# Routed experts run only for the tokens that chose them, from rows sorted by expert in device memory

## The chip, the cores and the metric

The kernel runs on one core of one Trainium2 chip. Its engines are TensorE (PE, with its weight loads shown as PEld), VectorE (DVE), ScalarE (ACT), GpSimd (POOL) and SyncE (SP, which issues the DMAs). The metric is the time of one execution in microseconds on the device, the median of three runs.

## What is computed

The reference is one adaLN transformer block with a mixture of experts, for 8 sequences of 256 tokens with 256 channels, in float32. Six modulation vectors per sequence come from `c`. Attention has 16 heads of 128. Its probabilities are summed over the queries of a head before they meet the values (`einsum('bhqk,bhkd->bhkd')`), so each key's value row is scaled by the sum of its column.

```python
h = layernorm(x) * (1 + ca) + sa
x = x + ga * attention(h, w_qkv, w_o)
h = layernorm(x) * (1 + cb) + sb
x = x + gb * ffn(h)

# ffn: 8 experts of 176 features, the 2 likeliest per token, and a shared one of 352
probs = softmax(xf @ gate_w.T)
weights, indices = top_k(probs, 2)
weights = weights / weights.sum(-1)
combine = einsum('tk,tke->te', weights, one_hot(indices, 8))
h = silu(einsum('td,edh->teh', xf, w_gate)) * einsum('td,edh->teh', xf, w_up)
out = einsum('teh,ehd,te->td', h, w_down, combine)
out += sigmoid(xf @ shgate_w) * (silu(xf @ shw_gate) * (xf @ shw_up)) @ shw_down
```

## The kernel before

Every product that must be accurate is made of three matmuls: each operand is split into a high part (rounded to the fast 32-bit matmul format) and the rest, and `three` (L472) issues high x high, high x low and low x high.

The attention stage goes over 8 batches `b` and, inside, 16 heads `h`; one pass of the body is a step. It is a software pipeline written out by hand: at step `h` PE makes queries and keys of head `h`, the scores of head `h-1`, the output projection of head `h-7` and the values of head `h-4` (the table `LAG`). DVE, ACT and POOL each have their own list in the same step, and every engine works its list in order. On DVE a step is: reciprocal of the row sums, `times_v`, `full_sum` (L1081), `row_max`, `split_qk` (L1057). On POOL: `half_sum` (L1369), `split_values` (L1381), `split_psum` (L1375). `full_sum` waits for POOL's half sum, and the scores of the next step wait for `split_qk`. The first layer norm of the next batch stands between DVE's stages at steps 8 to 10. Batches 1 to 6 are a hardware loop; the last is written out, with seven more steps behind it in which the pipeline drains.

The FFN stage computes all eight experts and the shared one for all tokens. It holds the tokens transposed, 512 to a tile (4 tiles), and goes over the 1,760 features in 14 blocks `j` of 128. A block takes 12 matmuls of 512 columns for gate and up, one that spreads the tokens' expert weights over the block's features (`spread_weights`, L666), and 6 for the way down. ACT makes the silu, DVE multiplies by up and by the spread weights, so a feature of an expert that a token did not choose is multiplied by zero. The first tile's blocks begin inside the drain (from `FFN_STEP`), while ACT and POOL still split the FFN weights; tiles 1 to 3 are a hardware loop. The second layer norm is made in groups of 512 tokens, the first in the last batch, the others within the first tile's blocks. Results are transposed back, added to `x1` and stored per tile.

Of the kernel before, what the change touches and what calls it, by code (L numbers as in the profile page):

```python
# [5 lines left out]
P = 128  # L27
ALU = mybir.AluOpType
# [12 lines left out]
def adaln_block(nc, x, w_qkv, w_o, gate_w, w_gate, w_up, w_down, shgate_w, shw_gate, shw_up,  # L41
                shw_down, cond, wmod, ident_in, spread_in, order_in, out):
    B, S, D = x.shape
    HD = w_o.shape[0]
    DH = P
# [3 lines left out]
    E, _, H = w_gate.shape  # L49
    HS = shw_gate.shape[1]  # L50
    NF = E * H + HS
    FT = -(-NF // P)
    FE = E * H // P
    NT = 512
    TILES = B * S // NT
    TPT = NT // P
    BPT = NT // S
    ROOT = float(DH) ** -0.25
    G = E + 1
    GP = G + G % 2  # L60
    UNITS = B * NH
    SLOTS = 4
    assert DC == 2 and TT == 2 and S == 256 and NH % 2 == 0 and FE * P == E * H
    rows_of = [min(P, NF - j * P) for j in range(FT)]

    ctx = ExitStack()
    with ctx:
        keep, early, late = ctx.enter_context(ExitStack()), ExitStack(), ExitStack()

        top = {}  # L70

        def sb(where, name, shape, dt=F32):
            n = 4
            for s in shape[1:]:
                n *= s
            start[name] = top.get(id(where), 0)
            top[id(where)] = start[name] + n
            return where.enter_context(nc.sbuf_tensor(name, shape, dt))

        start = {}  # L80

        def skip_to(where, name):

            n = start[name] - top.get(id(where), 0)
            assert n >= 0, name
            if n:
                sb(where, f"gap{len(start)}_before_{name}", [P, n // 4])
# [5 lines left out]
        ident = sb(keep, "ident", [P, P])  # L93
        mod = sb(keep, "mod", [P, 6, DC, B])
        x1 = sb(keep, "x1", [P, B * TT, D])

        staging = ExitStack()
        wraw = sb(staging, "wraw", [P, SLOTS, 4 * D])
        staging.close()
        xn2 = sb(keep, "xn2", [P, TPT, D])  # L100
        h2 = sb(keep, "h2", [P, DC, NT])
        h2_hi0 = sb(keep, "h2_hi0", [P, DC, NT], F32R)
        h2_lo0 = sb(keep, "h2_lo0", [P, DC, NT], F32R)
        assert SLOTS * 4 * D == (TPT * D) + 3 * DC * NT

        wq_hi = sb(early, "wq_hi", [P, NH, 3, DC, DH], F32R)
        wq_lo = sb(early, "wq_lo", [P, NH, 3, DC, DH], F32R)
        wo_hi = sb(early, "wo_hi", [P, NH, D], F32R)
        wo_lo = sb(early, "wo_lo", [P, NH, D], F32R)
        qk_hi = sb(early, "qk_hi", [P, 2, 2, S], F32R)  # L110
        qk_lo = sb(early, "qk_lo", [P, 2, 2, S], F32R)
        h_hi = sb(early, "h_hi", [P, DC, 2 * S], F32R)
        h_lo = sb(early, "h_lo", [P, DC, 2 * S], F32R)
        h_next = sb(early, "h_next", [P, DC, S])
        x_ln = sb(early, "x_ln", [P, TT, D])
        xn = sb(early, "xn", [P, TT, D])
        probs = sb(early, "probs", [P, 2, TT, S])
        psum_half = sb(early, "psum_half", [P, 2, S])
        psum = sb(early, "psum", [P, 2, S])
        psum_hi = sb(early, "psum_hi", [P, 2, S], F32R)  # L120
        psum_lo = sb(early, "psum_lo", [P, 2, S], F32R)
        x_res = sb(early, "x_res", [P, TT, D])
        ones = sb(early, "ones", [P, P], F32R)
        qsum = sb(early, "qsum", [P, 2, S])
        vals = sb(early, "vals", [P, 2, S])
        o_hi = sb(early, "o_hi", [P, 2, S], F32R)
# [1338 lines left out]
```

## Time and profile before

| | |
|---|---|
| median of 3 runs | 832.76 us (831.86 to 833.11) |
| the profiled execution's own time | 832.36 us |
| its span, first to last instruction | 830.5 us |
| PE, DVE, ACT, POOL busy | 798.9, 574.9, 434.7, 326.7 us |
| HBM read and written | 19.78 and 2.10 MB |

The span is what the trace shows; the time of the same execution is 1.9 us longer. Busy time of PE counts a matmul from its start to its modelled end, and matmuls overlap, so the share says whether PE ever waits, not how well it is filled.

### The profile page before, as it was taken

How to read it: one execution, taken by the hardware profiler on the slowest of the kernel's cores; microseconds unless marked ns; L12 is line 12 of the kernel's file. 1: busy time of each engine (PE TensorE's matmuls, PEld its weight loads, DVE VectorE, ACT ScalarE, POOL GpSimd, SP SyncE). 2: the span in 40 equal slices, each digit the busy share in tenths (PEclk: the TensorE clock that was granted, in tenths of full speed). 3: DMA queues.
4: the chain of work that ended last, by engine and by line, in shares of the span. 5: the costliest groups of instructions: out<-in, count | busy, mean ns of one | idle time of the engine just before them, and what ended most of it. 6: DMA issues, size and time to landing. Idle time of an engine off the chain costs nothing.

```text
span 830.5 us, 16404 instructions
## 1 busy us (share of the span) xinstructions
PE 798.9 (96%) x5396; PEld 714.3 (86%) x5396; DVE 574.9 (69%) x1245; ACT 434.7 (52%) x1246; POOL 326.7 (39%) x436
## 2 busy tenths in 40 slices
PE   5989999999999999999999999899999999999996
PEld 4878999999999999999999999666777777777774
DVE  4999688688688688688688877589474445445443
ACT  3767666666666666666666666646532222222221
POOL 3666555555555555555555544565500000000000
PEclk9999999999999999999999999999999999999998
DMA  8530000000000000000000004400000000000000
GB/s 253 160 111 15 2 2 26 0 0 25 0 0 25 0 0 25 0 0 25 0 0 13 1 2 144 137 2 0 1 1 26 0 1 25 0 0 0 25 0 25
DMA packets 29264, 22.32 MB, mean 27 GB/s; under 512 B 1706, under 2 KB 28699, under 8 KB 29229
## 3 DMA queue, kind: packets, MB, share of 16 engines
q1 hardware_dynamic: 29229, 21.88, 8.7%
q8 instruction: 18, 0.29, 0.2%
q14 instruction: 17, 0.14, 0.1%
HBM read 19.78 MB, written 2.10 MB: 26 GB/s over the span
## 4 chain that ended last, share of the span: by engine, by line
PE 86%; DVE 10%; issue 2%; ACT 1%; DMA 0%; POOL 0%; SPq 0%; DVEq 0%; ACTq 0%
PE bank L472 78%; PE bank L666 3%; PE bank L559 2%; PE bank L560 2%; DVE psum_half L1073 1%; DVE psum L1081 1%; DVE smax L1063 1%; DVE qk_lo L1057 1%; PE bank L490 1%; DVE wo_lo L953 1%; PE bank L721 1%; DMA x<-in_L_wmod 0%; DVE vals L1089 0%; PE bank L504 0%; DVE fu L1295 0%
## 5 line engine op out<-in xcount | busy, mean ns | idle before, releaser
L472 PE MATMUL bank<-h_hi,wq_hi 128*128 (+1 forms) x768 | 219.8, 286 | 4.5 <-DVE h_lo L953 4.5
L472 PE MATMUL bank<-h_hi,wq_lo 128*128 (+1 forms) x768 | 218.1, 284 | 0.0
L472 PE MATMUL bank<-h_lo,wq_hi 128*128 (+1 forms) x768 | 218.1, 284 | 0.0
L472 PEld LDWEIGHTS bank<-h_hi,wq_hi 128*128 128x128 f32 x768 | 148.3, 193 | 5.0 <-POOL wq_lo L1361 4.8
L1375 POOL TENSOR_TENSOR psum_lo<-psum,psum_hi 128x256 fp32r<-128x256 f32 x128 | 94.9, 741 | 137.1 <-ACT psum_hi L776 137.1
L472 PEld LDWEIGHTS bank<-h_hi,wq_lo 128*128 128x128 f32 x768 | 148.3, 193 | 0.0
L472 PEld LDWEIGHTS bank<-h_lo,wq_hi 128*128 128x128 f32 x768 | 148.2, 193 | 0.0
L776 ACT ACTIVATE qsum<-bank 128x256 f32<-128x256 f32 x128 | 48.9, 382 | 142.8 <-PE bank L560 142.8
L795 ACT ACTIVATE probs<-bank,smax 128x256 f32<-128x256 f32 x256 | 118.1, 470 | 0.0
L1081 DVE SCALAR_TENSOR_TENSOR psum<-probs,rinv,psum_half 128x256 f32<-128x256 f32 x128 | 104.5, 816 | 14.2 <-POOL psum_half L1369 13.2
L1063 DVE TENSOR_REDUCE smax<-bank 128x2 f32<-128x512 f32 x128 | 88.0, 688 | 27.7 <-PE bank L472 26.1
L1381 POOL TENSOR_TENSOR o_lo<-vals,o_hi 128x256 fp32r<-128x256 f32 x128 | 95.1, 743 | 28.9 <-ACT o_hi L776 28.2
L1089 DVE TENSOR_TENSOR vals<-bank,qsum 128x256 f32<-128x256 f32 x128 | 54.0, 422 | 63.8 <-ACT qsum L776 63.2
L1295 DVE TENSOR_TENSOR fu<-fs,bank 128x512 f32<-128x512 f32 (+1 forms) x56 | 38.5, 687 | 84.3 <-PE bank L472 81.2
L1369 POOL TENSOR_TENSOR psum_half<-probs,rinv 128x256 f32<-128x256 f32 x115 | 70.8, 616 | 63.5 <-DVE rinv L1067 62.5
L776 ACT ACTIVATE f_hi<-fu 128x512 fp32r<-128x512 f32 (+1 forms) x56 | 35.3, 631 | 108.7 <-DVE fu L1298 108.7
L1057 DVE SCALAR_TENSOR_TENSOR qk_lo<-bank,qk_hi 128x512 fp32r<-128x512 f32 x128 | 87.0, 680 | 3.0 <-ACT qk_hi L787 2.9
L787 ACT ACTIVATE qk_hi<-bank 128x512 fp32r<-128x512 f32 x128 | 77.0, 601 | 9.6 <-PE bank L472 9.6
L472 PE MATMUL bank<-qk_hi 128*128 128x256 f32 x256 | 74.0, 289 | 7.9 <-DVE qk_lo L1057 7.8
L472 PE MATMUL bank<-o_hi,wo_hi 128*128 128x256 f32 x256 | 72.7, 284 | 0.8 <-POOL o_lo L1381 0.8
L472 PE MATMUL bank<-o_hi,wo_lo 128*128 128x256 f32 x256 | 72.4, 283 | 0.0
L472 PE MATMUL bank<-o_lo,wo_hi 128*128 128x256 f32 x256 | 72.4, 283 | 0.0
(191 smaller groups left out, 1833.6 us busy)
## 6 DMA issues: line engine op xcount, KB each, us to landing
wraw<-in_L_attn_w_qkv SPq DMA_DIRECT2D x48, 128.0 KB, 2.6
x_ln<-in_L_attn_x SPq DMA_DIRECT2D x8, 256.0 KB, 3.1
wraw<-in_L_attn_w_o SPq DMA_DIRECT2D x16, 128.0 KB, 2.8
x_res<-in_L_attn_x SPq DMA_DIRECT2D x8, 256.0 KB, 2.7
out<-xn SPq DMA_DIRECT2D x4, 512.0 KB, 2.8
graw<-in_L_ffn_w_gate SPq DMA_DIRECT2D x2, 704.0 KB, 5.5
uraw<-in_L_ffn_w_up SPq DMA_DIRECT2D x2, 704.0 KB, 5.2
draw<-in_L_ffn_w_down SPq DMA_DIRECT2D x1, 1408.0 KB, 6.1
```

The costliest lines, as they stand in the source:

```text
L472: mm = nc.tensor.matmul(dst, lhs[k][i], rhs[k][j], start=start and k == 0 and m == 0, stop=stop and k == n - 1 and m == 2, skip_group_chec ...
L776: return nc.scalar.activation(dst, src, ACT.Copy)
L787: nc.scalar.activation(qk_hi[:, g % 2], qk_ps[g % 2], ACT.Copy, scale=ROOT).then_inc(qk_hi_done, 1)
L795: e = nc.scalar.activation(probs[:, r, t, :], s_ps[r][:, t, :], ACT.Exp, bias=smax[:, r, t:t + 1], scale=1.0, accum_out=rsum[:, r, t:t + 1])
L1057: nc.vector.scalar_tensor_tensor(qk_lo[:, g % 2], qk_ps[g % 2], ROOT, f32(qk_hi[:, g % 2]), ALU.mult, ALU.subtract).then_inc(qk_lo_done, 1)
L1063: nc.vector.tensor_reduce(smax[:, r, :], s_ps[r], AX_X, ALU.max, negate=True).then_inc(smax_done, 1)
L1081: nc.vector.scalar_tensor_tensor(psum[:, r, :], probs[:, r, 1, :], rinv[:, r, 1:2], psum_half[:, r, :], ALU.mult, ALU.add).then_inc(psum_d ...
L1089: nc.vector.tensor_tensor(vals[:, r, :], v_ps[r][:, 0, :], qsum[:, r, :], ALU.mult).then_inc(vals_done, 1)
L1295: nc.vector.tensor_tensor(fu[0:n, r, :], fs[0:n, :], bank[1][0:n, :], ALU.mult).then_inc(fu_done, 1)
L1369: nc.gpsimd.tensor_tensor(psum_half[:, r, :], probs[:, r, 0, :], rinv[:, r, 0:1].to_broadcast([P, S]), ALU.mult).then_inc(half_done, 1)
L1375: nc.gpsimd.tensor_tensor(psum_lo[:, r, :], psum[:, r, :], f32(psum_hi[:, r, :]), ALU.subtract).then_inc(psum_lo_done, 1)
L1381: nc.gpsimd.tensor_tensor(o_lo[:, r, :], vals[:, r, :], f32(o_hi[:, r, :]), ALU.subtract).then_inc(o_lo_done, 1)
```

## The change

The FFN no longer runs every expert on every token. Each token row that has been through the second norm is written to a device table `xs`, once for each of its two experts, at a row number counted up within that expert (`rows_for`). The table has 2,048 rows per expert and is cleared by eight DMAs during attention (`clear_rows`). A list of 39 blocks of 128 rows, each of one expert, is made on the chip (`list_blocks`): 17 full blocks from the first 12 token tiles, and 22 from all tiles with what is left. 39 covers any choice of experts. For each block, SP loads its 128 rows by a row number held in a register, PE reads the expert's number into a register and picks that expert's weights with it. The result of a block goes to a second table `ys`; at the end POOL gathers each token's two rows from it by a list of row numbers, and DVE adds them with their weights to the shared expert's result.

The unit of work is now an item of 128 rows: 16 shared items (`s`, one per token tile) and 39 routed ones (`r`), in the order 3 shared, 17 routed, 2 shared, 22 routed, 11 shared. Tokens are the stationary operand and weights the moving one: 352 columns for gate and up (two such products for a shared item), 256 on the way down. `iteration(i)` on PE transposes the rows of item i+1, makes gate and up of item i, transposes the features of item i-1 and makes the way down of item i-2; ACT and DVE follow the same numbering. The second layer norm, its modulation (two operations on POOL), the tokens' transposes and the gate logits move into the attention loop, one batch at a time: the norm of batch b-1 at steps 13 to 15 of batch b, the rest of it at steps 0 to 2 of batch b+1. The choice of experts for the first six batches, the row numbers and the first list stand in the last batch, on DVE; 32 scatters are issued by POOL, the first 20 at steps 9, 10, 15 and among the draining steps (`SCATTER_STEPS`). The last batch's tokens are chosen, placed and scattered during items 1 to 18. `SUM_AT` puts the sum of token tile t at iteration 50 + t.

```diff
+    FIRST = -(-(2 * NT0 * P - E * (P - 1)) // P)
+    BLOCKS = (2 * NT * P + E * (P - 1)) // P
+    SECOND = BLOCKS - FIRST
...
+    LEAD, MID = 3, 2
+    items = [("s", t) for t in range(LEAD)] + [("r", j) for j in range(FIRST)]
+    items += [("s", t) for t in range(LEAD, LEAD + MID)] + [("r", j) for j in range(FIRST, BLOCKS)]
+    items += [("s", t) for t in range(LEAD + MID, NT)]
...
+        SCATTER_STEPS = {9: 1, 10: 1, 15: 2, NH: 2, NH + 1: 2, NH + 2: 2, NH + 3: 3, NH + 4: 3, NH + 5: 4}
...
+        SUM_AT = {of_block[BLOCKS - 1] + 7 + t: t for t in range(NT)}
...
+            def clear_rows(e):
+                sp.dma_start(xs_v[e],
+                             zeros[:].unsqueeze(1).to_broadcast([P, 2 * CAP // P, P])).then_inc(xs_clear, 16)
...
+            def load_rows(j):
+                if j == 0:
...
+                if j >= RING:
+                    sp.wait_ge(xT_made, of_block[j - RING] + 1)
+                r = nc.sync.value_load(block_row[0:1, j:j + 1], min_val=0, max_val=E * CAP - P)
+                sp.dma_start(xg[:, j % RING, :], xs[bass.ds(r, P), :]).then_inc(xg_in[j % RING], 16)
+
+            def store_rows(j):
+                sp.wait_ge(down_out, of_block[j] + 1)
+                sp.dma_start(ys[j * P:(j + 1) * P, :], y_ring[:, j % Y_RING, :]).then_inc(ys_out[j % Y_RING], 16)
...
-            def spread_weights(t, j):
-
-                f = slice(j * P, j * P + rows_of[j])
-                weights = combT0[:] if isinstance(t, int) else combT[:, bass.ds(t * NT, NT)]
-                nc.tensor.matmul(bank[2][0:rows_of[j], :], spread[:, f], weights,
-                                 start=True, stop=True).then_inc(c_made, 1)
...
+            def products(dst, lhs, rhs):
+
+                for k, ((l_hi, l_lo), (r_hi, r_lo)) in enumerate(zip(lhs, rhs)):
+                    nc.tensor.matmul(dst, l_hi, r_hi, start=k == 0, stop=False)
+                    nc.tensor.matmul(dst, l_hi, r_lo, start=False, stop=False)
+                    mm = nc.tensor.matmul(dst, l_lo, r_hi, start=False, stop=k == len(lhs) - 1)
+                return mm
...
+            def item_tokens(i):
...
+                for c in range(DC):
+                    mm = nc.tensor.transpose(xT_ps[:, c, :], src[:, c * P:(c + 1) * P], ident[:])
...
+                    experts[n] = nc.tensor.value_load(block_e[0:1, n:n + 1], min_val=0, max_val=E - 1)
...
+                    q = bass.ds(experts[n], 1)
+                    mm = products(gu_ps[i % 2][0][:, 0:H2], tokens_,
+                                  [(eg_hi[:, q, c, :], eg_lo[:, q, c, :]) for c in range(DC)])
...
+                    mm = nc.tensor.transpose(fT_ps[0:m, k, :], feat[:, i % 2, at_:at_ + m], ident[:])
...
+            def iteration(i):
+                if i + 1 < NI:
+                    item_tokens(i + 1)
+                if 0 <= i < NI:
+                    item_features(i)
+                if 0 <= i - 1 < NI:
+                    item_turned(i - 1)
+                if 0 <= i - 2 < NI:
+                    item_down(i - 2)
...
+            def add_products(t):
...
+                link(sum_chain, stt(y1[:, t, :], y1[:, t, :], weight[:, 0, t:t + 1], hrow[:, t, :], ALU.mult, ALU.add))
+                link(sum_chain, stt(y1[:, t, :], y2[:, t, :], weight[:, 1, t:t + 1], y1[:, t, :], ALU.mult, ALU.add))
+                link(sum_chain, tt(y1[:, t, :], y1[:, t, :], gb_rows[:, t // TT, :], ALU.mult))
+                tt(x1[:, t, :], x1[:, t, :], y1[:, t, :], ALU.add).then_inc(x2_done, 1)
...
+            def modulate2(b):
...
+                nc.gpsimd.tensor_tensor(tokens[:], tokens[:], wide(1), ALU.mult).then_inc(h2_mul, 1)
+                pool.wait_ge(h2_mul, b + 1)
+                nc.gpsimd.tensor_tensor(tokens[:], tokens[:], wide(0), ALU.add).then_inc(h2_done, 1)
...
-            def rows2_lo(g):
-                pool.wait_ge(h2_hi_done, g)
-                hi, low = rows_parts(g)
-                nc.gpsimd.tensor_tensor(low[:], h2[:], f32(hi[:]), ALU.subtract).then_inc(h2_lo_done, 1)
...
+            def scatter(n):
...
+                nc.gpsimd.indirect_dma_start(
+                    out=xs, out_offset=bass.IndirectOffsetOnAxis(ap=row_i[:, k, t:t + 1], axis=0),
+                    in_=hrow[:, t, :], in_offset=None, bounds_check=E * CAP - 1,
+                    oob_is_err=False).then_inc(row_dma[t], 16)
...
+            def gather(t, k):
+                if t == 0 and k == 0:
+                    pool.wait_ge(out_rows_ready, 1)
+                    for r in range(Y_RING):
+                        pool.wait_ge(ys_out[r], 16 * len(range(r, BLOCKS, Y_RING)))
+                nc.gpsimd.indirect_dma_start(
+                    out=(y1, y2)[k][:, t, :], out_offset=None, in_=ys,
+                    in_offset=bass.IndirectOffsetOnAxis(ap=out_row[:, k, t:t + 1], axis=0),
+                    bounds_check=BLOCKS * P - 1, oob_is_err=False).then_inc(row_dma[t], 16)
...
+            sent = 0
+            for k in range(NH + LAG["split"]):
+                step(B - 1, k) if k < NH else step(B, k - NH)
+                for e in EG_STEPS.get(k - 1, ()):
+                    if e < EG_POOL:
+                        gate_up_lo(e)
+                for n in range(sent, sent + SCATTER_STEPS.get(k, 0)):
+                    scatter(n)
+                sent += SCATTER_STEPS.get(k, 0)
+            for n in range(sent, 2 * NT):
+                scatter(n)
+            for t in range(NT):
+                for k in range(2):
+                    gather(t, k)
```

What a stretch of PE's list in the FFN stage holds before: the end of one block of 128 features, gate and up, the spread of the weights, the way down. Names: `g`, `u`, `d` are the gate, up and down weights, `f` the features, `h` the tokens.

```order
L472 MATMUL bank<-h_lo,u_hi 128x512
L666 MATMUL bank<-combT,spread 128x512
L472 MATMUL bank<-f_hi,d_hi 128x512 [waits f_lo_done]
L472 MATMUL bank<-f_hi,d_lo 128x512
L472 MATMUL bank<-f_lo,d_hi 128x512
L472 MATMUL bank<-f_hi,d_hi 128x512
L472 MATMUL bank<-f_hi,d_lo 128x512
L472 MATMUL bank<-f_lo,d_hi 128x512
```

And now, the first part of one iteration among routed items: the transposes of the next item's rows, the register load for it, then gate and up of this item. `xg` are the loaded rows, `eg` the experts' gate and up weights, `xT` the transposed rows.

```order
L697 MATMUL bank<-ident,xg 128x128 [waits xT_lo_done,xg_in4]
L697 MATMUL bank<-ident,xg 128x128
L702 TENSOR_LOAD block_e
L702 ISA x2
L678 ISA [waits feat_done,xT_lo_done]
L678 MATMUL bank<-eg_hi,xT_hi 128x352
L679 REGISTER_ALU
L679 MATMUL bank<-eg_lo,xT_hi 128x352
L680 MATMUL bank<-eg_hi,xT_lo 128x352
L678 ISA
L678 MATMUL bank<-eg_hi,xT_hi 128x352
L679 REGISTER_ALU
```

Matmuls of 512 columns with fixed weights have become matmuls of 352 and 256; a load into a register (`TENSOR_LOAD`) and register instructions (`ISA`, `REGISTER_ALU`) stand between the transposes and the matmuls.

POOL's list in the draining steps before, with value splits among weight splits:

```order
L1407 TENSOR_TENSOR u_lo<-uraw,u_hi 128x2x128
L1381 TENSOR_TENSOR o_lo<-vals,o_hi 128x256 [waits o_hi_done]
L1413 TENSOR_TENSOR d_lo<-draw,d_hi 128x256 [waits d_hi_done] x2
L1406 TENSOR_TENSOR g_lo<-graw,g_hi 128x2x128 [waits gu_hi_done]
L1407 TENSOR_TENSOR u_lo<-uraw,u_hi 128x2x128
L1381 TENSOR_TENSOR o_lo<-vals,o_hi 128x256 [waits o_hi_done]
L1413 TENSOR_TENSOR d_lo<-draw,d_hi 128x256 [waits d_hi_done]
```

And now, in the same steps to the end of the value splits and the first gather (`DMA xs` is a scatter, `DMA y` a gather):

```order
L1491 TENSOR_TENSOR probs<-probs,rinv 128x256 [waits rinv_done]
L1503 TENSOR_TENSOR o_lo<-vals,o_hi 128x256 [waits o_hi_done]
L1497 TENSOR_TENSOR psum_lo<-psum,psum_hi 128x256 [waits psum_hi_done]
L1550 DMA xs<-hrow,row_i 16384x256 x2
L1503 TENSOR_TENSOR o_lo<-vals,o_hi 128x256 [waits o_hi_done]
L1550 DMA xs<-hrow,row_i 16384x256 x3
L1503 TENSOR_TENSOR o_lo<-vals,o_hi 128x256 [waits o_hi_done]
L1550 DMA xs<-hrow,row_i 16384x256 x3
L1503 TENSOR_TENSOR o_lo<-vals,o_hi 128x256 [waits o_hi_done]
L1550 DMA xs<-hrow,row_i 16384x256 x8
L1550 DMA xs<-hrow,row_i 16384x256 [waits hrow_done,rows_ready]
```

The weight splits have left these steps, and two or three scatters now stand in front of each value split. Of the 32 gathers, the first waits for every block's store.

## Rows read from the trace of the kernel before

**Rows 1.** The page, parts 1 and 2: busy time of each engine; PE's granted clock.

```profile
PE 798.9 (96%) x5396; PEld 714.3 (86%) x5396; DVE 574.9 (69%) x1245; ACT 434.7 (52%) x1246; POOL 326.7 (39%) x436
...
PEclk9999999999999999999999999999999999999998
```

**Rows 2.** The page, part 4: the chain that ended last, by engine.

```profile
PE 86%; DVE 10%; issue 2%; ACT 1%; DMA 0%; POOL 0%; SPq 0%; DVEq 0%; ACTq 0%
```

**Rows 3.** Windows: length, busy us (instructions) by engine, granted clock, DMA share, GB/s.

```profile
0.00:20.00 20.00, 9.81 (x49) 9.38 (x49) 9.99 (x30) 6.55 (x11) 5.90 (x8) 1.00 0.81 255
...
200.00:300.00 100.00, 100.00 (x837) 100.00 (x836) 76.27 (x160) 63.38 (x208) 53.73 (x78) 1.00 0.02 5
...
530.00:540.00 10.00, 7.86 (x47) 6.25 (x45) 1.79 (x4) 7.21 (x15) 6.23 (x9) 1.00 0.41 145
...
720.00:760.00 40.00, 40.00 (x159) 28.47 (x158) 18.59 (x29) 10.08 (x17) 0.00 (x0) 1.00 0.00 0
```

**Rows 4.** Timeline, PE in FFN: start, duration (us), engine, line, operation.

```profile
808.97 0.39 PE L472 MATMUL bank<-f_hi,d_lo 128*128 128x512 f32 x1
...
809.20 0.40 PE L472 MATMUL bank<-f_lo,d_hi 128*128 128x512 f32 x1
...
813.77 0.39 PE L472 MATMUL bank<-f_hi,d_lo 128*128 128x512 f32 x1
```

**Rows 5.** Timeline, PE in the attention loop, around four transposes.

```profile
308.74 0.60 PE L517 MATMUL bank<-ident,yT 128*128 128x128 f32 x4
309.10 0.36 PE L472 MATMUL bank<-h_hi,wq_hi 128*128 x1
309.30 0.28 PE L472 MATMUL bank<-h_hi,wq_lo 128*128 x1
309.42 0.28 PE L472 MATMUL bank<-h_lo,wq_hi 128*128 x1
```

**Rows 6.** Groups by line: busy us, mean ns of one, idle before them.

```profile
L1381 POOL TENSOR_TENSOR o_lo<-vals,o_hi 128x256 fp32r<-128x256 f32 x128 | 95.1, 743 | 28.9 <-ACT o_hi L776 28.2
...
L1089 DVE TENSOR_TENSOR vals<-bank,qsum 128x256 f32<-128x256 f32 x128 | 54.0, 422 | 63.8 <-ACT qsum L776 63.2
...
L1361 POOL TENSOR_TENSOR wq_lo<-wraw,wq_hi 128x768 fp32r<-128x768 f32 x16 | 29.5, 1846 | 19.1 <-ACT wo_hi L776 19.1
...
L666 PEld LDWEIGHTS bank<-combT,spread 18*128 18x128 f32 (+1 forms) x56 | 10.1, 180 | 22.0 <-issue 22.0
...
L490 PE MATMUL bank<-x 128*128 128x8 f32 x48 | 7.4, 284 | 2.9 <-DMA x<-in_L_wmod 2.9
...
L1218 DVE TENSOR_TENSOR rest_small<-rest_small 128x96 f32<-128x96 f32 x2 | 0.5, 258 | 0.1
```

**Rows 7.** Timeline of one attention step, DVE, POOL and PE.

```profile
269.47 0.68 DVE L1057 SCALAR_TENSOR_TENSOR qk_lo<-bank,qk_hi 128x512 fp32r<-128x512 f32 x1
...
270.38 0.62 POOL L1369 TENSOR_TENSOR psum_half<-probs,rinv 128x256 f32<-128x256 f32 x1 [0.41 <-DVE rinv L1067]
...
271.30 1.03 DVE L1081 SCALAR_TENSOR_TENSOR psum<-probs,rinv,psum_half 128x256 f32<-128x256 f32 x1
...
271.78 0.28 PE L472 MATMUL bank<-qk_hi 128*128 128x256 f32 x1
```

**Rows 8.** Timeline, DVE in a step where POOL is idle beside it.

```profile
302.77 0.47 DVE L1081 SCALAR_TENSOR_TENSOR psum<-probs,rinv,psum_half 128x256 f32<-128x256 f32 x1
```

**Rows 9.** Timeline, PE at the seam: last queries and keys, last projection.

```profile
519.77 0.28 PE L472 MATMUL bank<-h_lo,wq_hi 128*128 128x256 f32 x1
...
546.51 0.28 PE L472 MATMUL bank<-o_lo,wo_hi 128*128 128x256 f32 x1
```

**Rows 10.** DMA issues: line, queue, count, KB each, median us to landing.

```profile
wraw<-in_L_attn_w_qkv SPq DMA_DIRECT2D x48, 128.0 KB, 2.6
```

**Rows 11.** Timeline of SP's queue.

```profile
504.56 1.40 SPq L444 DMA_DIRECT2D graw<-in_L_ffn_shw_gate  x1
```

**Rows 12.** Timeline, SP at the end.

```profile
827.35 0.37 SPq L461 DMA_DIRECT2D out<-xn  x1
```

More of the change, by code:

```diff
@@ L75, in sb @@
                 n *= s
[L76 to L87, printed above, removed]
+            assert off % 32 == 0 and BASE + off + n <= 229368, name
+            return nc.alloc_sbuf_tensor_at(name, shape, dt, offset=BASE + off)
@@ L586, in step @@
                     x_transposes(b + 1)
-                if h == STEP_YT and not (isinstance(b, int) and b == 0):
+                if h == STEP_YT and some(b, 1):
                     y_transposes(b - 1)
             x_transposes(0)
-            for h in range(NH):
-                step(0, h)
-            with pe.Fori(1, B - 1) as b:
+            for b in range(2):
                 for h in range(NH):
                     step(b, h)
-            tra, trb = (bank[i][:].rearrange("p (c s) -> p c s", c=2) for i in (5, 6))
@@ L715, in out_transposes @@
[L715 to L723 removed]
+            with pe.Fori(2, B - 1) as b:
+                for h in range(NH):
+                    step(b, h)
@@ new lines, in iteration @@
+            def iteration(i):
[7 more added lines that the diff above has]
+                    item_down(i - 2)
+            for k in range(LAG["wo"]):
+                step(B, k)
+                if k == 1:
+                    token_transposes(B - 2)
+                if k == 3:
+                    logits(B - 2)
+                if NH + k >= K_FIRST:
+                    iteration(NH + k - K_FIRST - 1)
@@ L769, in _ @@
+            y_transposes(B - 1)
+            for i in range(LAST_YT, NI + 2):
+                iteration(i)
+                if i == TOKENS7_AT:
+                    token_transposes(B - 1)
+                if i == LOGITS7_AT:
+                    logits(B - 1)
+                if i == RANK_AT:
+                    ranks(1)
         @block.scalar
@@ new lines, in iteration @@
+            def iteration(i):
+                if i + 1 < NI:
+                    item_tokens(i + 1)
+                between(i, 0)
+                if 0 <= i < NI:
+                    item_product(i)
+                between(i, 1)
+                if 0 <= i - 1 < NI:
+                    item_turned(i - 1)
+                between(i, 2)
+                if i in SUM_AT:
+                    add_products(SUM_AT[i])
+            for k in range(LAG["wo"]):
+                if k < LAG["split"]:
+                    step(B, k)
+                weights_at(NH + k)
+                if NH + k >= K_FIRST:
+                    iteration(NH + k - K_FIRST - 1)
@@ L1454 @@
-    arrays["spread"] = spread.reshape(2 * (experts + 1), -1)
-    ranks = np.arange(experts, 0, -1, dtype=np.float32)
-    arrays["order"] = np.tile(ranks, (P, 1))
-    nc = bacc.Bacc("TRN2", target_bir_lowering=False, num_devices=1)
-    args = [nc.dram_tensor(f"in_{n}", a.shape, mybir.dt.from_np(a.dtype), kind="ExternalInput").ap()
-            for n, a in arrays.items()]
-    out = nc.dram_tensor("out", arrays["L0_attn_x"].shape, F32, kind="ExternalOutput").ap()
-    adaln_block(nc, *args, out)
@@ L1464 @@
+    out = nc.dram_tensor("out", a["L0_attn_x"].shape, F32, kind="ExternalOutput").ap()
+    adaln_block(nc, *args, *scratch, out)
+    r = run_bass_kernel_spmd(nc, [{f"in_{n}": v for n, v in arrays.items()}], core_ids=[0])
     return r.results[0]["out"]
```

1471 lines of the change are left out of this document (806 added, 665 removed).

## The prediction

> **What bounds the kernel now.** The page first: PE is busy 96% of the span and its granted clock stays at full speed, 2.4 GHz, until the last slice [rows 1]. The chain that ended last agrees: 86% of it is PE, 10% DVE, 0% DMA [rows 2]. Then the windows, since a mean over two stages says little about either. In the attention stage (200 to 300 us) PE is busy for all of the 100 us beside DVE at 76, ACT at 63 and POOL at 54; in the FFN stage (720 to 760) for all of 40 us beside DVE at 19, ACT at 10, POOL at 0; at the seam between them (530 to 540) for 7.9 of 10 [rows 3]. So both stages are PE's, and what counts in either is the distance from one matmul to the next, not the duration that a group prints, because matmuls overlap. 256 columns come every 0.12 us (309.30 to 309.42) [rows 5], 512 columns every 0.23 us (808.97 to 809.20) [rows 4]; in between, 352 columns should come every 0.16 us (0.12 + 0.11 x 96/256). In FFN one block of 128 features for 512 tokens recurs every 4.80 us (808.97 to 813.77) [rows 4]: 19 matmuls, and 14 blocks x 4 tiles of them, 269 us. The attention stage ends, for PE, with the last queries and keys at 519.9 [rows 9].
>
> The sum is made on the profiled execution: span 830.5, own time 832.36, so 1.9 us lie outside the span. The median of the runs, 832.76, is 0.4 above it.
>
> **Part 1, the attention stage.** Its matmuls stay. Added on PE for six pairs of tiles: four transposes of the tokens, and four logit matmuls. Four transposes take 0.44 us beyond the two matmuls that follow (308.74 to 309.42 less 2 x 0.12) [rows 5], and a matmul of few columns 0.15 us (7.4 us over 48) [rows 6], so 6 x 1.06 = 6.3 us; about 2 us net of the logits, transposes and gate work that the last batch loses (8 transposes, 6 matmuls of 512 columns, some small ones: about 3.3), and about 1.2 for the 14 rank matmuls: **+4**. The second layer norm moves into the loop on DVE, at steps 13 to 15. The same instructions already stand there for the first norm at steps 8 to 10, in a stage where PE never idles [rows 3], so I charge nothing; if that cover fails it is part of the second rival below. POOL gets two tensor operations of 128x512 at step 0: between 0.74 us for 256 and 1.85 for 768 [rows 6], 1.3 each, 2.6 us ahead of the half sum. Behind the half sum stand, in DVE's order, the sum, the row maximum and the split of queries and keys. The half sum ends at 271.00 and DVE takes it up at 271.30; the split ends at 270.15 and PE wants it at 271.78 [rows 7], 1.6 us of room. POOL's own gap before the half sum eats 0.4 and DVE's 0.3 more; 2.6 - 0.4 - 0.3 - 1.6 leaves 0.3 a batch: **+2** (0, and 15 if there were no room at all).
>
> In the last batch DVE also chooses experts (23 operations of 96 elements at 0.26 [rows 6], 5.9 us), places rows (7, 1.8), lists blocks (17, 4.6) and splits shared and expert weights (2,880 elements a partition at 0.42 us for 256 [rows 6], 4.8): 17 us in 13 steps, where DVE has 0.91 us free per step of 3.84 (23.7 of 100 us) [rows 3], 11.9. That leaves 5; POOL's five splits of 704 elements at some 1.7, two of them in one step with 1.8 us free, add about 3: **+8** (0 to 20). The last queries and keys end at 519.9 + 14 = 534.
>
> **Part 2, the seam.** From step 15 on, where the last queries and keys are made, POOL issues indirect DMAs ahead of its last value split: 2, 2, 2, 2, 3, 3, 14 in all, and both operations on the tokens of the seventh batch. What one occupies of POOL, **p**, no row shows: POOL issues no DMA before. Bounds: the bytes at the 255 GB/s of the first 20 us [rows 3], 128 KB, 0.5 us; or the whole time from issue to landing of a 128 KB transfer, 2.6 [rows 10]. I take the issue of a transfer in many small pieces on SP, 1.4 us [rows 11], rounded to 1.3, as the nearest kind of work. The Trainium skill's "DMA: Bandwidth & Descriptors", section "Anatomy of one DMA", puts about 2.0 us plus bytes at 436 GB/s on a DMA from GpSimd, most of it completion; if POOL had to sit through that, p would be 2.3 and the whole sum 804, which no row here shows. POOL's own work over these steps is four rounds of 0.62 + 0.74 + 0.74, three of 0.74, and 2.6: 13.2 us [rows 6, 7]. So the seam is 13.2 + 14 p = 31.4, against 26.6 before, from 519.9 to the last projection at 546.5 [rows 9], which had FFN work in it. POOL is in order, so each value split waits for the scatters ahead of it, and PE's projection for the split. The first item starts at 534 + 31.4 = **565**.
>
> **Part 3, the items.** Removed: 269 us of FFN blocks with their expert mask (L666). Added, a routed block: 2 + 2 transposes (0.1 each with the change-over, 0.5), 6 matmuls of 352 columns (0.97), 6 of 256 (0.72): 2.19 us. A shared tile: 2 + 3 transposes (0.6), 12 of 352 (1.94), 9 of 256 (1.08): 3.62. ACT has four operations an item and DVE three, of about 0.4 [rows 6], so they fit under PE with room, and every buffer is free a whole iteration ahead. New in PE's order is the load of the expert's number into a register after each routed block's transposes: one load and three register instructions ahead of the next matmul, and seven more among the matmuls. It costs 0 if PE's order runs ahead, up to the 1.4 us that SP's own order takes for a DMA [rows 11]; the nearest row is PE's idle time put down to issue before the matmul whose address hangs on the loop's register, 22.0 over 56, 0.39 [rows 6]. The Trainium skill's "DMA: Bandwidth & Descriptors", section "Latency and other measured facts", has a floor of about 0.6 us for such a load; by it the items would take 8 us more and the sum would be 766. With 0.39: 39 x 2.58 + 16 x 3.62 = 101 + 58 = **159** (144 to 198). DVE's second round (norm, choice, lists) is some 20 us in iterations 1 to 18; each has about 1.3 us free beside three operations of 0.42, but some parts are 2 to 3 us long, so I add **6**. The first routed block wants 24 scatters landed: four of them after the seam (4 p), landing 2.6 [rows 10], SP's register load and issue (1.3), loading 2.6, less two shared tiles, 7.2: 4 p - 0.7 = **4.5**. PE ends at 565.4 + 169.5 = 735.
>
> **Part 4, the tail.** Gathers start when the last routed block is stored: before PE's last 11 iterations (nine shared tiles at 3.62 and two short ones, 35 us), and storing takes 2.7. They end 32 p later plus a landing: 735 - 35 + 2.7 + 32 p + 2.6 = 747 at p = 1.3. DVE sums one tile per iteration from iteration 50, so nine are left when PE ends; each is four operations of 128x256 at 0.42 to 0.47 [rows 6, 8] with three waits between them: 2.0 us (3.0 if POOL's traffic slows DVE as it does at 271.30, 1.03 us) [rows 7]. 9 x 2.0 = 18: **753**. The last rows go out as now, 3.2 us from issue to the span's end (827.35 to 830.5) [rows 12]: 756, and 1.9 outside: **758 us**.
>
> **Rivals.** *Indirect DMAs at the landing price*, p = 2.6: the seam grows by 18.2, the first block's wait by 5.2, and the gathers end 53.5 us behind PE, with one sum behind them, 55.5 for 18: 758 + 18.2 + 5.2 + 37.5 = 819. For it: POOL has never issued a DMA in this trace; against: on SP a transfer holds the queue for less than it takes to land, 1.4 us in the long row shown [rows 11] beside 2.6 [rows 10]. *DVE or POOL becomes the bound of the loop*: the norm's 4.8 us a batch (four operations at 0.42, twelve small ones at 0.26 [rows 6]) and POOL's 2.6 come out in full in six batches, 44 us instead of 2: 800. Against it speaks the first norm, which costs PE nothing. *No new wait bites* (p at 0.5, hidden register loads, nothing lost in the last batch or to DVE's second round): 758 - 14 - 15 - 8 - 6 = 715. *On the other side*: the same p decides. Beyond 1.43 each us of p costs 14 + 4 + 32 = 50 us; from 819 at 2.6 it takes another 0.27, so **from p = 2.9 the kernel is slower** than 832.4; at 3.2 it takes 849. *PE's clock falls* to 1.2 GHz in the items' gaps: 2.19 and 3.62 double, +143 us, 901. Against it: in 530 to 540 PE was busy 7.9 of 10 us and the clock stayed at 1.00 [rows 3]; items should keep it busier. *The routing does not cut the work*: 39 blocks are fixed by the code, so there is no way to this one.
>
> **How the numbers follow.** Forecast, 730 to 785: 0.56. Less waiting, 690 to 730: 0.17. Landing price, 785 to 830: 0.13. Loop bound: 0.06. Slower by p: 0.05; by the clock: 0.03. A measurement of this kernel tells about 0.2% from no change. Faster: 0.56 + 0.17 + 0.13 + 0.05 = 0.91 (a hundredth of the loop case ends within 0.2%); slower 0.08. For 8 in 10 I leave out the upper part of the landing case, half of the loop case, both slower ones and the lowest tail, which is the sum without new waits: 715 to 810.
>
> **What would show each step right or wrong.** PE's last queries and keys at about 534 and its first shared item at about 565; POOL's spacing between two gathers (p), which moves the seam, the first routed block and the tail together; the distance between routed items, 2.6 us, with idle time put down to issue after the register load; granted clock 1.00 in the items; DVE's sums back to back after PE's last matmul, about 18 us of them. A gather spacing over 2 us, or idle PE in the loop behind the half sum, would make the prediction wrong upward; gathers that land long before DVE wants them with sums much shorter than 2 us, downward.

## The result, and the profile after

| | before | after |
|---|---|---|
| median of the runs compared | 832.31 us (4 runs) | 769.79 us (766.66 to 770.18, 4 runs) |
| ratio, 95% interval | | 0.9243 [0.9215, 0.9271] |
| the profiled execution: time, span | 832.36, 830.5 us | 769.67, 767.9 us |

The change is faster, and the time lies within the forecast range, 12 us above the forecast of 758. The page's first and second part and its chain, for the changed kernel, answer to [rows 1, 2]:

```profile
PE 692.2 (90%) x5372; PEld 677.3 (88%) x5372; DVE 562.2 (73%) x1412; ACT 436.5 (57%) x1328; POOL 380.9 (50%) x474
...
PEclk9999999999999999999999999978956899999995
...
PE 72%; DVE 15%; POOL 5%; issue 5%; DMA 1%; ACT 1%; SPq 0%; DVEq 0%; POOLq 0%; ACTq 0%
```

PE has 107 us less to do and is still nine tenths busy, but the chain has moved: PE fell from 86% to 72%, DVE and POOL stand in it with 15 and 5, and the clock has a hole at two thirds of the span. The windows, with the columns of [rows 3], say where:

```profile
200.00:300.00 100.00, 100.00 (x838) 100.00 (x837) 77.55 (x187) 63.73 (x207) 57.62 (x80) 1.00 0.11 32
...
490.00:500.00 10.00, 7.74 (x52) 7.33 (x51) 8.40 (x26) 3.96 (x14) 4.97 (x8) 0.85 0.25 80
500.00:510.00 10.00, 10.00 (x58) 10.00 (x58) 4.51 (x13) 4.50 (x13) 2.45 (x4) 0.64 0.18 49
...
570.00:580.00 10.00, 4.32 (x18) 3.62 (x18) 4.65 (x7) 2.55 (x6) 8.42 (x9) 0.50 0.22 87
...
630.00:640.00 10.00, 7.52 (x49) 6.00 (x48) 8.79 (x36) 3.96 (x13) 5.99 (x6) 1.00 0.38 132
...
660.00:700.00 40.00, 40.00 (x295) 38.21 (x293) 20.44 (x55) 22.75 (x72) 0.00 (x0) 1.00 0.32 100
```

The attention loop is as full as it was. The last batch (490 to 510) has waits and then 58 matmuls in 10 us where 86 fit. At the seam (570 to 580) PE is busy for 4.3 us of 10 at half the clock, beside a POOL at 8.4. The routed items at the end of their stretch are PE's alone again. PE's marks, from its timeline: the last queries and keys, the last projection, the first shared item's features, the first routed block's transposes and the last matmul, which answer to [rows 9]:

```profile
539.22 0.28 PE L493 MATMUL bank<-h_lo,wq_hi 128*128 128x256 f32 x1
...
580.24 0.41 PE L493 MATMUL bank<-o_lo,wo_hi 128*128 128x256 f32 x1
...
580.74 0.64 PE L678 MATMUL bank<-sg_hi,xT_hi 128*128 128x352 f32 x1
...
593.86 0.69 PE L697 MATMUL bank<-ident,xg 128*128 128x128 f32 x2 [3.58 <-DMA xg<-xs]
...
746.80 0.28 PE L680 MATMUL bank<-sd_hi,fT_lo 96*128 96x256 f32 x1
```

POOL's timeline from step 15 on, with what it waited for in brackets. L1491 is the half sum, L1497 the split of the summed probabilities, L1550 a scatter, L1503 a value split, L1560 a gather:

```profile
542.12 0.62 POOL L1491 TENSOR_TENSOR probs<-probs,rinv 128x256 f32<-128x256 f32 x1
...
544.88 0.73 POOL L1497 TENSOR_TENSOR psum_lo<-psum,psum_hi 128x256 fp32r<-128x256 f32 x1 [1.45 <-ACT psum_hi L794]
545.76 1.48 POOL L1550 DMA_INDIRECT xs<-hrow,row_i  x1
547.55 0.97 POOL L1550 DMA_INDIRECT xs<-hrow,row_i  x1 [0.31 <-issue]
...
550.72 1.40 POOL L1497 TENSOR_TENSOR psum_lo<-psum,psum_hi 128x256 fp32r<-128x256 f32 x1 [0.88 <-ACT psum_hi L794]
...
578.22 0.74 POOL L1503 TENSOR_TENSOR o_lo<-vals,o_hi 128x256 fp32r<-128x256 f32 x1
...
588.34 0.97 POOL L1550 DMA_INDIRECT xs<-hrow,row_i  x1 [0.30 <-issue]
...
714.61 1.05 POOL L1560 DMA_INDIRECT y<-ys,out_row  x1 [72.11 <-DMA ys<-y_ring]
715.96 1.02 POOL L1560 DMA_INDIRECT y<-ys,out_row  x1 [0.30 <-issue]
...
756.33 1.13 POOL L1560 DMA_INDIRECT y<-ys,out_row  x1 [0.30 <-issue]
```

An indirect DMA occupies POOL for about 1.0 us, and 0.30 pass before the next: 32 gathers take 41.72 us from first to last, 1.35 each with some long ones. The chain that ended last passes through POOL from the last batch to the first routed block, and behind it no longer, but through PE, ACT and DVE. Its pieces at the seam (start, length, what):

```profile
577.23 0.97 POOL xs L1550
578.22 0.74 POOL o_lo L1503
579.12 1.26 POOL xs L1550
...
587.06 0.97 POOL xs L1550
588.34 2.39 DMA xs<-hrow,row_i
...
591.80 2.02 DMA xg<-xs
```

And the end, DVE's timeline: the first of the sums that run back to back, the next one, and the last operation:

```profile
745.50 0.47 DVE L1434 SCALAR_TENSOR_TENSOR y<-y,weight,hrow 128x256 f32<-128x256 f32 x1
...
747.34 0.48 DVE L1434 SCALAR_TENSOR_TENSOR y<-y,weight,hrow 128x256 f32<-128x256 f32 x1
...
765.33 0.42 DVE L1437 TENSOR_TENSOR x<-x,y 128x256 f32<-128x256 f32 x1
```

Eleven sums of 1.84 us follow each other without waiting for a gather: the last gather is issued at 756.33 and lands at 759.24, and its tile's sum begins only at 763.84.

### The profile page after: what moved, and what is told of

It reads as the page before. It is cut to its first block, busy times and chain, and to the rows that moved or that the text cites. A ratio compares the mean times of both kernels' runs of the same rounds, so it can differ in the third digit from the quotient of the medians.

```text
span 767.9 us, 17435 instructions
## 1 busy us (share of the span) xinstructions
PE 692.2 (90%) x5372; PEld 677.3 (88%) x5372; DVE 562.2 (73%) x1412; ACT 436.5 (57%) x1328; POOL 380.9 (50%) x474
## 4 chain that ended last, share of the span: by engine, by line
PE 72%; DVE 15%; POOL 5%; issue 5%; DMA 1%; ACT 1%; SPq 0%; DVEq 0%; POOLq 0%; ACTq 0%
PE bank L493 50%; PE bank L678 5%; PE bank L680 4%; PE bank L679 4%; POOL xs L1550 2%; PE bank L735 2%; PE bank L626 2%; PE bank L627 2%; DVE probs L1122 2%; DVE psum L1129 2%; DVE smax L1113 1%; PE bank L697 1%; DVE qk_lo L1107 1%; POOL probs L1491 1%; DVE y L1435 1%
## 5 line engine op out<-in xcount | busy, mean ns | idle before, releaser
L493 PE MATMUL bank<-h_hi,wq_hi 128*128 (+1 forms) x768 | 222.8, 290 | 3.0 <-DVE h_lo L979 3.0
L1497 POOL TENSOR_TENSOR psum_lo<-psum,psum_hi 128x256 fp32r<-128x256 f32 x128 | 96.2, 752 | 140.3 <-ACT psum_hi L794 140.3
L493 PEld LDWEIGHTS bank<-h_hi,wq_lo 128*128 128x128 f32 x768 | 150.5, 196 | 0.0
L493 PEld LDWEIGHTS bank<-h_lo,wq_hi 128*128 128x128 f32 x768 | 150.4, 196 | 0.0
L1129 DVE SCALAR_TENSOR_TENSOR psum<-probs,rinv 128x256 f32<-128x256 f32 x128 | 96.1, 750 | 30.4 <-POOL probs L1491 29.3
L1503 POOL TENSOR_TENSOR o_lo<-vals,o_hi 128x256 fp32r<-128x256 f32 x128 | 95.0, 742 | 24.3 <-ACT o_hi L794 24.2
L1491 POOL TENSOR_TENSOR probs<-probs,rinv 128x256 f32<-128x256 f32 x115 | 70.8, 616 | 59.6 <-DVE rinv L1117 58.5
L794 ACT ACTIVATE psum_hi<-psum 128x256 fp32r<-128x256 f32 x128 | 53.9, 421 | 71.8 <-DVE psum L1129 71.2
L493 PE MATMUL bank<-o_hi,wo_hi 128*128 128x256 f32 x256 | 75.0, 293 | 15.7 <-POOL o_lo L1503 13.6
L1560 POOL DMA_INDIRECT y<-ys,out_row x32 | 33.4, 1044 | 81.6 <-DMA ys<-y_ring 72.1
```

The source lines that it names most:

```text
L493: mm = nc.tensor.matmul(dst, lhs[k][i], rhs[k][j], start=start and k == 0 and m == 0, stop=stop and k == n - 1 and m == 2, skip_group_chec ...
L794: return nc.scalar.activation(dst, src, ACT.Copy)
L1129: nc.vector.scalar_tensor_tensor(psum[:, r, :], probs[:, r, 1, :], rinv[:, r, 1:2], probs[:, r, 0, :], ALU.mult, ALU.add).then_inc(psum_do ...
L1491: nc.gpsimd.tensor_tensor(probs[:, r, 0, :], probs[:, r, 0, :], rinv[:, r, 0:1].to_broadcast([P, S]), ALU.mult).then_inc(half_done, 1)
L1497: nc.gpsimd.tensor_tensor(psum_lo[:, r, :], psum[:, r, :], f32(psum_hi[:, r, :]), ALU.subtract).then_inc(psum_lo_done, 1)
L1503: nc.gpsimd.tensor_tensor(o_lo[:, r, :], vals[:, r, :], f32(o_hi[:, r, :]), ALU.subtract).then_inc(o_lo_done, 1)
```

## The experiments

Two theories at the start. **POOL's chain**: 24 scatters, the routed blocks, 32 gathers and the sums set the time, and PE's shared items and projections only fill in. **PE's path**: the time is PE's, lengthened by what it waits for, so that a wait taken away comes back in the time. All kernels are the changed one with the edit shown, and ratios are to the same kernel before, with 95% intervals.

**Last batch thinned (e1).** What DVE does beside attention in the last batch, apart from the row numbers and its splits of expert weights, is spread or moved into the draining steps (with a call for the list in their loop):

```diff
-        CHOICE_STEPS = {3: (0,), 5: (1, 2), 6: (3, 4)}
-        EXP_STEP = 4
+        CHOICE_STEPS = {3: (0,), 4: (1,), 5: (2,), 6: (3,), 7: (4,)}
+        EXP_STEP = 3
-        LIST_STEPS = {9: (0,), 10: (1,)}
-        SHARED_STEPS = {8: 0, 9: 1}
+        LIST_STEPS = {NH: (0,), NH + 1: (1,)}
+        SHARED_STEPS = {NH: 0, NH + 1: 1}
```

> The last attention batch keeps only what the scatters need on DVE: the choice of experts spread over steps 3 to 7 in five parts, the first list of blocks and both shared weight splits moved into the draining steps. Theory (DVE's extra work in the last batch makes PE wait 2.2 and 2.9 us, and each wait is followed by 6 to 10 us at the lower clock, a matmul each 0.21 us for 0.12): PE's last queries and keys move from 539.2 to about 531, the clock in 490 to 530 stays near 1.00, and the time falls by 6 to 8 us, to 762. Rival (the delay comes from POOL's weight splits or the rank matmuls): last queries and keys at 537 or later, time 768 to 771.

760.65 us, ratio 0.9147 [0.9134, 0.9159], 8 us under the changed kernel by the ratios. The window that held 58 matmuls holds 86:

```profile
500.00:510.00 10.00, 10.00 (x86) 10.00 (x86) 6.83 (x18) 5.67 (x17) 5.95 (x9) 1.00 0.31 92
```

The last queries and keys end at 529.39 for 539.22, the wait at step 7 is 0.92 us for 2.16, and the one at step 12 is gone. What DVE had been given in the last batch was the cause, partly through the clock. The moved work was not free: from the last queries and keys to the last projection it is 43.0 us here, 41.0 in the changed kernel and 41.7 to 42.0 in e4, e7 and e8. The clock alone is seen in executions whose program is the changed kernel's up to the last queries and keys: e7 and e8 below, with the same choice of experts in the same steps, reach them at 534.13 and 535.38, e4 at 536.25. The window of e7:

```profile
500.00:510.00 10.00, 10.00 (x86) 10.00 (x85) 8.00 (x25) 7.49 (x19) 4.23 (x6) 1.00 0.28 88
```

So 3 to 5 us of the profiled execution's delay come with a longer spell at 1.2 GHz, which follows the wait of 2.16 us in one execution and not in another; the rest is in the main the waits themselves.

**Scatters behind the value splits (e2).**

```diff
-        SCATTER_STEPS = {9: 1, 10: 1, 15: 2, NH: 2, NH + 1: 2, NH + 2: 2, NH + 3: 3, NH + 4: 3, NH + 5: 4}
+        SCATTER_STEPS = {9: 1, 10: 1}
```

> The 20 scatters that stood in step 15 and among the draining value splits are issued behind the last value split, nothing else is changed. Theory (POOL's order, not PE, carries the path: scatters, routed blocks, gathers): PE's last projection moves from 580 to about 562, but the 22 scatters behind the split take 22 x 1.28 = 28 us, so the first routed block starts at about 592 as before, and the time stays within 4 us of 769.8. Rival (the value splits behind the scatters are the loss, so the seam's 18 us come back): 752.

772.74 us, 0.9293 [0.9278, 0.9307], some 4 us slower than the changed kernel by the ratios. The last projection comes at 563.99 for 580.24, and nothing is gained: PE then stands still for the rows of the first routed block, which arrive 1 us later than in the changed kernel.

```profile
594.93 0.48 PE L697 MATMUL bank<-ident,xg 128*128 128x128 f32 x1 [23.36 <-DMA xg<-xs]
```

Here the last queries and keys came at 534.75, so the executions to compare with are those of e4, e7 and e8. There the last of the first 24 scatters is issued between 584.04 and 586.34, here at 589.40: POOL waits 9.3 us for ACT and DVE from the last queries and keys on (5.0 in the changed kernel), in which scatters among the value splits would have stood.

**Late scatters, eight shared tiles ahead (e3).** As e2, with `LEAD` 8 for 3.

> As the late scatters, and eight shared tiles instead of three ahead of the first routed block (six instead of eleven behind the last). Theory (shared tiles fill the time of the scatters, and the last batch's norm and choice, which stand behind the items in DVE's order, are done before the first routed block): first routed block at about 594, 39 routed at 2.2 and 2 shared at 3.5 without gaps to 687, gathers 43 us to 730, one or two sums behind them: 740 (733 to 750). Rival (the first routed block sets the end, whatever PE does before it, and the second round still costs 7 us in the routed items): 765 to 770.

765.51 us, 0.9206 [0.9192, 0.9220]: the rival's figure, and 25 us above what I expected. The first routed block started where I had it, at 595.92. Two things were wrong in my expectation. The second round of norm and choice hangs on iteration numbers, and eight more shared tiles do not take it out of the routed items: its rows were scattered from 621.43 on, 26 us behind the first routed block, and PE's transposes for the last block came at 700.87, as in the changed kernel (700.78). And PE's last matmul moved from 746.80 to 729.10 without use, since the gathers, 714.61 to 756.50, stayed where they were. That settles the two theories for the tail: 18 us of PE were worth some 3 us by the ratios.

**Sums three iterations earlier (e4).**

```diff
-        SUM_AT = {of_block[BLOCKS - 1] + 7 + t: t for t in range(NT)}
+        SUM_AT = {of_block[BLOCKS - 1] + 4 + t: t for t in range(NT)}
```

> The sum of token tile t stands at iteration 47 + t instead of 50 + t in DVE's order, nothing else is changed. Theory (eleven sums of 1.83 us back to back behind PE's last matmul set the end; the last gather is issued at 756.3 and lands some 2 us later, before DVE wants it at 763.8): three sums fewer in the tail, 5.5 us, of which the gathers let 4.4 through: 765.4. Rival (gathers set the end already): 769 to 771.

763.69 us, 0.9179 [0.9162, 0.9196], with gathers at the same times (last at 756.23) and the last sum at 760.85 instead of 765.33: 4.5 us in the traces, 5.3 by the ratios. DVE's sums, not the gathers, ended the changed kernel; behind this edit the gathers do.

**POOL's chain shortened (e5).** e1 and e4 together, and all eight gate and up splits on DVE in the drain, so that POOL has time for a scatter in each step:

```diff
+        EG_STEPS = {NH: (0,), NH + 1: (1,), NH + 2: (2, 3), NH + 3: (4, 5), NH + 4: (6, 7)}
+        ED_STEPS = {NH + 3: (0,), NH + 4: (1, 2), NH + 5: (3, 4, 5, 6, 7)}
+        EG_POOL = 0
+        SCATTER_STEPS = {9: 1, 10: 1, 11: 1, 12: 1, 13: 1, 14: 1, 15: 2, NH: 2, NH + 1: 2, NH + 2: 2, NH + 3: 2, NH + 4: 2}
```

> The thinned last batch and the early sums together, and the experts' gate and up splits taken off POOL: all eight on DVE in the draining steps, so that POOL issues one scatter in each of steps 9 to 14, two in step 15, ten among five draining steps and only six behind the last value split. Theory (the end is set by POOL's chain: 24 scatters, routed blocks, 32 gathers): four scatters of 1.28 us fewer between step 15 and the first routed block, which starts at about 581 for 586 in the thinned kernel; gathers end at 743; sums and store 7 us behind the last gather as in the run with early sums: span 749, time 751 (747 to 755). Rival (the gain of the early sums and that of the thinned batch overlap, or DVE's eight splits of some 0.9 us delay the draining steps by as much): 757 to 761.

748.62 us, 0.9000 [0.8981, 0.9018]. The last of the 24 scatters is issued at 571.67 (588.34 in the changed kernel, 580.51 in e1), the first routed block starts at 578.53, the last gather goes out at 739.46. The gains add up: by the ratios 8 us are e1's, 5 e4's and 7 come on top with the shorter chain.

**Row numbers for the gathers later (e6), and in small pieces (e9).** e5, with

```diff
-        OUT_ROWS_AT = {(17, 1): 0, (18, 1): 1}
+        OUT_ROWS_AT = {(26, 1): 0, (29, 1): 1}
```

and in e9 the same operations in five parts at 26, 28, 30, 32 and 34.

> As the run before it, and the rows for the gathers (4.6 us of DVE) are worked out in iterations 26 and 29 instead of 17 and 18, where PE waited 1.21 and 0.90 us for DVE's split features. Theory (DVE's second round is what holds the routed items at 2.6 us instead of 2.2 until it is over): 2 us less than the run before it. Rival (the wait moves on to those iterations, or the second list's rows bind there): the same time.

> As e5_pool_chain, and the rows for the gathers are worked out in five pieces of 0.6 to 1.1 us in iterations 26, 28, 30, 32 and 34 instead of two of 2 and 2.6 us (in 17 and 18, or in 26 and 29, where PE waited 1.15 and 1.36 us for them just as well). Theory (a piece of work on DVE delays PE by what it exceeds DVE's free time in one item, about 1 us in 2.2): those two waits go, 2 us less than e5_pool_chain, 746 to 747, no PE wait over 0.3 us behind iteration 20. Rival (any work added to DVE there delays PE by its length): the same time, five waits.

750.17 us, 0.9023 [0.9005, 0.9041], and 749.71 us, 0.9008 [0.8993, 0.9024]: neither differs from e5. The waits of PE between 640 and 662, where the moved work stands (total, times, longest), e6 first, then e9:

```profile
PE bank L735 <- DVE fT_lo L979: 2.5, 2, 1.4
```

```profile
PE bank L735 <- DVE fT_lo L979: 0.2, 1, 0.2
```

In e6 the two waits moved along with the work, and four items there are 3.8 us longer in all than at 2.2 us each. In e9 they are gone from the list, and yet the stretch from the first to the last routed block takes 106.3 us (577.97 to 684.31) for 105.9 in e5: eight items in a row that hold a piece or stand next to one are 2.4 to 2.7 us apart instead of 2.2, 2.7 us in all, so the 2.5 us gained where the work had been (7.47 for 9.97 across the two shared items) are spent again. The rival's time came, its five waits did not, and its price is too high: 4.6 us of work on DVE cost 2.7. My reading of a free microsecond an item was wrong. That each engine's part of a routed item follows another's, so that DVE's idle time is no room for more work, fits this but is not shown.

**A scatter in front of POOL's wait (e10).** e9, with the first scatter of each step from 15 on ahead of `split_psum` instead of behind it.

> As e9_small_pieces, and from step 15 on the first scatter of a step stands ahead of POOL's split of the summed probabilities, where POOL waits 0.88 us for ACT in each of five steps, instead of behind it. Theory (POOL's chain from step 15 to the last scatter sets the first routed block): 0.88 us less for each of four or five steps, some 3.5 us less than e9_small_pieces: 743. Rival (the split stands 0.4 us later in each step, and PE's values wait for it, so the steps keep their length): the same time.

748.12 us, 0.8999 [0.8984, 0.9015], not told apart from e5 or e9. In the traces the first routed block starts 1.9 us earlier than in e9 (576.10 for 577.97) and the span is 2.0 shorter; half of what I expected. In one step POOL then waits 3.01 us for DVE's reciprocal.

**What an indirect DMA's time goes by (e7).** The gathers take half the rows (`y1[0:64, t, :]`) for tiles 0 to 7 and half the elements, 128 of each row, for tiles 8 to 15; the sums are cut to the same parts.

> A measurement of the disputed cost by itself: the gathers of token tiles 0 to 7 take 64 rows instead of 128, those of tiles 8 to 15 take 128 rows of 128 elements (512 B) instead of 256; the sums are cut to the same parts, so the output leaves out half of each tile's routed and shared sum. Theory (POOL's time for an indirect DMA goes by its rows): spacing 1.3 us falls to about 0.8 for 64 rows and stays 1.3 for short rows. Rivals: by bytes (0.8 for both), or a fixed price (1.3 for both).

One execution, 761.55 us; its sums are shorter too and its last batch went faster, so the time says nothing of the gathers. Two gathers of 64 rows, and two of 128 short rows, on POOL's timeline:

```profile
717.04 0.94 POOL L1565 DMA_INDIRECT y<-ys,out_row  x1 [0.31 <-issue]
718.29 0.94 POOL L1565 DMA_INDIRECT y<-ys,out_row  x1 [0.30 <-issue]
...
743.03 1.00 POOL L1565 DMA_INDIRECT y<-ys,out_row  x1 [0.30 <-issue]
744.34 1.06 POOL L1565 DMA_INDIRECT y<-ys,out_row  x1 [0.30 <-issue]
```

1.25 and 1.31 us, for 1.31 in the median of the changed kernel: half the rows save a twentieth, half the bytes nothing. Within these sizes it is a price for each instruction. Fewer instructions were not tried.

**Fixed experts (e8).**

```diff
-                    experts[n] = nc.tensor.value_load(block_e[0:1, n:n + 1], min_val=0, max_val=E - 1)
+                    experts[n] = n % E
```

> PE takes the weights of expert n mod 8 for routed block n instead of a number loaded into a register, so the 39 loads and the register instructions on PE are gone (and the output has wrong experts). Forecast's price (0.39 us for each block): 15 us less where PE sets the pace, up to the 3 or 4 us that the gathers let through in the tail: routed items 0.39 us apart less, 755 to 766. Rival (PE's order runs ahead of its matmuls and hides the load): items 2.2 us apart as now, time 767 to 771.

763.45 us, 0.9183 [0.9160, 0.9206]. The groups of the two transposes of each routed block, from 661 on (duration; first and last start), the changed kernel's first, then this one's:

```profile
L697 PE MATMUL bank<-ident,xg x38: 270/272/276, 661.2 to 700.9; 128*128 128x128 f32 x38
```

```profile
L697 PE MATMUL bank<-ident,xg x32: 270/272/275, 661.3 to 693.2; 128*128 128x128 f32 x32
```

Nineteen blocks stand 39.6 us from first to last (less 0.1 from the first to the second transpose of a pair), 2.20 apart; here sixteen take 31.8, 2.12 apart. The load costs 0.08 us a block there, 3 us in all. From the first routed block to the last it is 102.4 us (590.70 to 693.11) for 106.9, 0.12 a block, with what PE waits for beside it and a clock of 0.83 for 0.66 in 590 to 600; e1, e4 and e7, with the load, take 107 to 108. Another 3.2 us of this run's gain lie ahead of the items, in the last batch's clock (535.38 for 539.22), so the ratio overstates the load.

## Why the prediction was right, and where it was off

The direction and the sequence held, and the sum ends 12 us off because the items were too dear by 3 us and two stages ahead of them too cheap by 15:

| step | forecast | measured |
|---|---|---|
| last queries and keys | 519.9 + 14 = 534 | 539.2 |
| seam, to the first shared item | 31.4, to 565 | 41.5, to 580.7 |
| items | 169.5, to 735 | 166.4, to 747.1 |
| tail, to the span's end | 21, to 756 | 20.8, to 767.9 |
| outside the span | 1.9 | 1.8 |

- **Attention loop, +4 and +2.** The sum came out, its parts by luck. From batch to batch the changed kernel falls behind by 1.32 us (1.83 at one batch's start, 3.15, 4.47 and 5.79 at the next ones) for 1.36 in the forecast. All of it are PE's added matmuls, 0.43 where the transposes stand and 0.89 where the logits do, eight matmuls in the trace instead of the four that I counted:

```profile
411.38 0.96 PE L568 MATMUL bank<-gwT,yT 128*128 128x10 f32 x8
```

POOL's 0.3 did not come: PE is busy for all of 200 to 300, and waits for nothing from 200 to 460. The norm in the loop cost PE nothing either.
- **Last batch, +8.** The mechanism was right, and the size depends on the execution: the last batch adds 13.7 in the profiled one and 8.7 in e7, where some 7 were forecast for all that changes in it. What I left out of this term is the clock: a wait of 2 or 3 us can be followed by matmuls 0.21 us apart instead of 0.12. I had weighed the clock only for the items, and there it stayed at 1.00 from 600 on; it fell in the last batch and at the seam.
- **Seam, 13.2 + 14 p.** p = 1.3 was right (1.28 for scatters, from 586 to 588). The step that failed is the count of POOL's list, in its start and in its waits. "From step 15 on, where the last queries and keys are made" begins with that step's half sum, to which POOL comes at 542.12, 2.9 us behind PE's last queries and keys at 539.22. From there to the end of the last value split at 578.96 it takes 36.8 us for 31.4. Of these 5.4 us too many, 4.1 are waits for ACT ahead of the split of the summed probabilities (1.45 and three times 0.88), which the sum of POOL's own work put at nothing; the rest are operations that took longer, such as a scatter of 1.48. Another 1.8 us of projection and transposes follow. The waits could be read before the change, in POOL's waits at the seam, 519 to 547 (total, times, longest):

```profile
POOL psum_lo L1375 <- ACT psum_hi L776: 3.5, 4, 0.9
```

A sum over one engine's list starts when that engine gets to it, and its waits belong to it.
- **Items.** The routed block's matmuls were right (2.12 for 2.19). The register load was mis-sized: 0.08 to 0.12 us for 0.39, as e8 showed, because PE's order runs ahead of its matmuls. The trace has the 39 loads (shortest, median and longest in ns; first and last start):

```profile
L702 PEldq TENSOR_LOAD <-block_e x39: 297/302/492, 593.9 to 700.1; - x39
```

The last one starts 0.7 us before the two transposes that stand ahead of it in PE's list (700.78), so most of its time is hidden. The Trainium skill ("DMA: Bandwidth & Descriptors", "Latency and other measured facts") gives a floor of about 0.6 us for such a load. The trace does not agree, with 0.30 in the median, and the measurement decides. What was saved was spent in the first items, which ran at the lower clock (0.66 in 590 to 600), and in DVE's second round: between 600 and 650 PE was busy 43 of 50 us, 7 lost for 6 forecast. The wait for the first routed rows was 3.58 us for 4.5.
- **Tail.** Right in sum and kind: sums back to back behind PE, hidden gathers. Eleven sums of 1.84 us stood there for nine of 2.0; the first begins 1.6 us before PE ends, and the way out is 1 us shorter than forecast.
- **Rivals.** The landing price did not come, nor the loop bound. p was right, and with it the case of a slower kernel fell away. What no rival of mine said is that POOL's list, rather than PE's, carries the time from step 15 of the last batch to the first routed block, as e2 shows. In the tail neither does alone: in the changed kernel DVE's last sum, behind PE's items, begins 4.6 us after the last gather has landed (e4 takes that off), and with PE out of the way the gathers end it (e3). Of the 20 us that e5 takes off, 7 are the shorter list's.

The Trainium skill's rule for a GpSimd DMA ("DMA: Bandwidth & Descriptors", "Anatomy of one DMA") is 2.0 us and bytes at 436 GB/s, by its figures an estimate of 2.3 us for 128 KB. This trace has 2.9 us from issue to landing in the median, and 1.3 between two: POOL does not sit through the transfer.

Open: why the clock fell in one execution and not in another whose program is the same to there was not tried, and what is left of the 106 us of the routed stretch (39 blocks at 2.2 and two shared at 3.5 would be 93) was only traced to DVE's second round in part.

## What to carry to other kernels

An engine that is half idle can carry the path: count the instructions of its own list in order, from the time at which that engine gets to them, and follow them into the next stage. Before filling PE's gaps, ask which transfers the end hangs on; PE that finishes 18 us earlier was worth some 3 us here. Idle time of an engine inside a tight chain of hand-overs was no free room here, and small pieces hid little better than large ones: the same 4.6 us of work cost PE's items 2.7 in five pieces and 3.8 in two, which the times do not tell apart; in the draining steps, where that engine waits for others, such work cost 1 to 2 us (e1) for the 5 to 10 that it had cost in the last batch.

## What the runs showed of the hardware

An indirect DMA costs POOL 1.25 us with 64 rows of 1 KB and 1.3 with 128 rows of 512 B or 1 KB: within these sizes a price for each instruction. A load into a register of PE takes 0.30 us in the median and costs 0.08 to 0.12 a block, since it runs ahead of the matmuls. And a program that is the same up to there, with the same wait of about 2.2 us in the last batch, went on at a granted clock of 0.64 in 500 to 510 in one execution and of 1.00 in three others (e4, e7, e8), which makes 3 to 5 us at the last queries and keys.
